# One layer of a state-space mixer and an FFN: each engine's pieces of a round in another order

**Profile.** How to read it: one execution, slowest core, us unless ns; L and a number is a source line. 1 busy time by engine, 2 the same in 40 slices (tenths; PEclk the granted TensorE clock), 3 DMA queues, 4 the chain that set the end, 5 groups by cost and what they waited for, 6 DMA issues and landing times.

```text
span 1173.9 us, 20456 instructions
## 1 busy us (share of the span) xinstructions
PE 1046.5 (89%) x7541; PEld 687.4 (59%) x7541; DVE 952.6 (81%) x1989; ACT 716.2 (61%) x1265; POOL 638.7 (54%) x894
## 2 busy tenths in 40 slices
PE   4687899999999999989999999998999999999977
PEld 3264465565656566565656656565665656565653
DVE  7878789787888978788887978797897879788742
ACT  3654665748475674847566584757657484765633
POOL 6553274654637375564737465473746646373653
PEclk9997899999999999999999999999999999999988
DMA  6000000000000000000010100000010000000000
GB/s 174 1 1 1 19 6 32 1 16 22 10 28 6 32 1 21 17 11 28 5 33 1 37 1 10 28 6 32 6 33 1 11 28 10 28 6 15 1 19 18
DMA packets 24675, 22.16 MB, mean 19 GB/s; under 512 B 5352, under 2 KB 24064, under 8 KB 24576
## 3 DMA queue, kind: packets, MB, share of 16 engines
q1 hardware_dynamic: 24576, 20.84, 5.7%
HBM read 12.45 MB, written 8.39 MB: 18 GB/s over the span
## 4 chain that ended last, share of the span: by engine, by line
DVE 53%; ACT 18%; POOL 10%; PE 9%; issue 8%; DMA 1%; DVEq 0%; POOLq 0%; SPq 0%
DVE acc L971 15%; PE ps_f L1327 4%; ACT r L629 4%; DVE r L1047 4%; DVE xn L1039 3%; ACT ysq L610 3%; DVE yb L1009 3%; DVE xn L889 3%; ACT rT L633 2%; DVE dtw L936 2%; DVE Mb L981 2%; POOL hd L389 2%; DVE yg L1020 2%; DVE rT L1051 2%; ACT L602 2%
## 5 line engine op out<-in xcount | busy, mean ns | idle before, releaser
L424 POOL TENSOR_TENSOR rT<-r,rT 128x512 f16<-128x512 f32 x96 | 112.1, 1169 | 135.3 <-ACT rT L633 134.4
L1327 PE MATMUL ps_f<-xn2T,w_up 128*128 128x512 f16 x474 | 116.8, 383 | 22.8 <-DVE r L1047 22.1
L1426 PEld LDWEIGHTS ps_y<-tok,Mb 128*128 128x128 f32 x1024 | 126.0, 194 | 15.5 <-issue 8.2
L1047 DVE SCALAR_TENSOR_TENSOR r<-ps_f,r 128x512 f32<-128x512 f32 x79 | 54.0, 683 | 87.7 <-ACT r L629 51.7
L1426 PE MATMUL ps_y<-tok,Mb 128*128 128x64 f32 x1024 | 122.9, 274 | 0.0
L408 POOL TENSOR_TENSOR ygl<-yg,ygh 128x512 f16<-128x512 f32 x64 | 73.9, 1154 | 88.1 <-ACT ygh L614 88.1
L1327 PE MATMUL ps_t<-w_o,ygT 128*128 128x256 f16 x768 | 96.0, 275 | 28.2 <-DVE tok L995 24.8
L618 ACT ACTIVATE x2h<-xn 128x256 f16<-128x256 f32 x64 | 26.5, 415 | 129.2 <-DVE xn L1039 129.2
L1327 PEld LDWEIGHTS ps_t<-w_o,ygT 128*128 128x128 f16 x768 | 71.9, 100 | 52.2 <-DVE tok L995 33.6
L1488 PE MATMUL ps_f<-w_dn,rT 128*128 128x256 f16 x768 | 93.3, 276 | 2.8 <-ACT rT L633 2.3
L633 ACT ACTIVATE rT<-r 128x512 f16<-128x512 f32 x128 | 80.3, 628 | 17.1 <-DVE r L1047 17.1
(11 more groups left out here) (277 smaller groups left out, 2850.5 us busy)
## 6 DMA issues: line engine op xcount, KB each, us to landing
x_sb<-in_L_attn_u SPq DMA_DIRECT2D x16, 512.0 KB, 3.9
out<-ob SPq DMA_DIRECT2D x64, 128.0 KB, 1.7
tok<-in_L_attn_in_proj_w SPq DMA_DIRECT2D x1, 1280.0 KB
rT<-in_L_ffn_w_fc SPq DMA_DIRECT2D x1, 1024.0 KB, 7.9
rT<-in_L_ffn_w_proj SPq DMA_DIRECT2D x1, 1024.0 KB, 10.1
raw_out<-in_L_attn_out_proj_w SPq DMA_DIRECT2D x1, 512.0 KB, 5.4
raw_u<-in_L_ffn_u SPq DMA_DIRECT2D x1, 64.0 KB, 9.7
tok<-in_L_attn_in_proj_w SPq DMA_DIRECT2D x1, 8.0 KB
```

The lines of the kernel that those rows point to most:

```text
L424: nc.gpsimd.tensor_tensor(rT[:, LO, j], r2[:, j % 2], rT[:, HI, j], ALU.subtract).then_inc(rl_done, 1)
L1047: V.scalar_tensor_tensor(r2[:, j % 2], bank[:, :], 0.0, r[:, j % 2], ALU.max, ALU.mult).then_inc(r2_done, 1)
L1327: i = mm(ps, lhs(wp, xp, k), rhs(wp, xp, k), start=(a == 0 and k == 0), stop=(a == 2 and k == kk - 1))
L1426: i = mm(ps_y[:, h * HD:(h + 1) * HD], Mb[:, 2 * (c % 2) + h // 4, h % 4, :], Xdt[:, c % 2, h * HD:(h + 1) * HD], start=True, stop=True)
```

**Starting point.**

| | before |
|---|---|
| median of three runs | 1173.97 us |
| the profiled execution | 1175.66 us |
| its span | 1173.9 us |
| TensorE (PE) busy | 1046.5 us, 89% |
| VectorE (DVE) busy | 952.6 us, 81% |
| ScalarE (ACT) busy | 716.2 us, 61% |
| GpSimd (POOL) busy | 638.7 us, 54% |
| weight loads (PEld) busy | 687.4 us, 59% |
| mean granted TensorE clock | 0.981 |

**Reference program.**

```python
# mixer (8 heads of 64, state of 128)
zxbcdt = u @ in_proj_w.T                  # z 512, xBC 768, dt 8
xBC = silu(conv(xBC) + conv_b)            # four taps, each channel by itself
dt = softplus(dt + dt_bias); dA = exp(dt * A)
h = h * dA_t + x_t * (dt_t * B_t)         # a scan over the 512 tokens
y_t = h . C_t + D * x_t
y = norm_w * y * rsqrt(mean(y * y) + EPS) * silu(z)
mixer = y @ out_proj_w.T
# FFN (hidden 1024)
h = x @ (tern(w_fc) * scale).T + gate * (x @ v.T @ fast_b.T @ u.T)
r = max(h, 0)
ffn = (r * r) @ (tern(w_proj) * scale).T
x = x + mixer(layernorm(x)); x = x + ffn(layernorm(x))
```

**Modification.** The bodies of the four functions `round_` are written anew: the same pieces, each called as often as before with the same operands, in another order; the loops over the chunks are written out. A few semaphore waits between pieces stand elsewhere to fit the new order. The `hook` calls place the weight preparation of the first round. In the diff the removed lines are cut (they stand in the kernel above), and each added or kept line shows the new order.

```diff
@@ -430,43 +430,57 @@
     nc.gpsimd.tensor_tensor(ob[:, c % 2], ot[:, c % 2], x2[:, q, c], ALU.add).then_inc(ob_done, 1)
 def round_(s, q, ffn=True, nxt=True, hook=lambda k: None):
...
+    p = 1 - q
+    if ffn:
+        stats2(s - 1, 3)
         low2(s - 1, 2)
...
         low2(s - 1, 3)
+    if nxt:
+        input_stats(s + 1)
+    if ffn:
         relu_low(s - 1, 0)
...
         relu_low(s - 1, 1)
     x_state(s, q, 0)
+    if nxt:
+        input_low(s + 1)
+    hook(1)
+    x_state(s, q, 1)
     if ffn:
         relu_low(s - 1, 2)
+    decay_state(s, q, 1)
+    rms(s, 0)
+    add_skip(s, 1)
+    x_state(s, q, 2)
+    gate_low(s, 0)
+    if ffn:
         relu_low(s - 1, 3)
...
         relu_low(s - 1, 4)
...
+    decay_state(s, q, 2)
+    if ffn:
+        relu_low(s - 1, 5)
+    rms(s, 1)
+    add_skip(s, 2)
+    gate_low(s, 1)
+    rms(s, 2)
+    stats2(s, 0)
+    hook(2)
+    if ffn:
+        result(s - 1, p, 0)
+    low2(s, 0)
+    gate_low(s, 2)
+    add_skip(s, 3)
+    stats2(s, 1)
+    rms(s, 3)
+    low2(s, 1)
+    hook(3)
+    hook(4)
+    if ffn:
+        result(s - 1, p, 1)
+    gate_low(s, 3)
+    stats2(s, 2)
+    if ffn:
+        result(s - 1, p, 2)
+        result(s - 1, p, 3)
 def finish(s, q):
     low2(s, 2)
@@ -633,95 +647,104 @@
     nc.scalar.activation(rT[:, HI, j], r2[:, j % 2], ACT.Copy).then_inc(rh_done, 1)
 def round_(s, q, ffn=True, nxt=True, hook=lambda k: None):
+    p = 1 - q
     if ffn:
         gate_copy(s - 1, 3)
+    conv_init(s, 3)
+    conv_silu(s, 0)
+    if ffn:
         high2(s - 1, 2)
...
+    conv_init(s, 4)
     conv_silu(s, 1)
...
+    conv_silu(s, 2)
     if ffn:
         high2(s - 1, 3)
     conv_init(s, 5)
...
+    hook(0)
+    if ffn:
+        copy2(s - 1, p, 2)
+    conv_silu(s, 3)
     gate_silu(s, 0)
...
+    if ffn:
+        copy2(s - 1, p, 3)
+    b_copy(s)
     conv_silu(s, 4)
     conv_silu(s, 5)
+    if ffn:
+        relu(s - 1, 0)
+    gate_silu(s, 2)
+    gate_silu(s, 1)
     gate_silu(s, 3)
...
+    g_copy(s)
+    if ffn:
+        relu(s - 1, 1)
         relu_high(s - 1, 0)
...
     decay_matrix(s, 0, 0)
     decay_matrix(s, 0, 1)
     hook(0.5)
     if ffn:
+        relu(s - 1, 2)
+        relu_high(s - 1, 1)
+        relu(s - 1, 3)
+    if nxt:
+        input_high(s + 1)
+    state_copy(s)
+    if ffn:
         relu_high(s - 1, 2)
...
+    decay_matrix(s, 1, 0)
+    if ffn:
         relu(s - 1, 4)
         relu_high(s - 1, 3)
...
+    hook(1)
+    decay_matrix(s, 1, 1)
+    square(s, 0)
     if ffn:
         relu_high(s - 1, 4)
...
+    decay_matrix(s, 2, 0)
+    hook(1.5)
+    gate_high(s, 0)
+    decay_matrix(s, 2, 1)
+    if nxt:
+        input_copy(s + 1, HI)
+    if ffn:
+        relu(s - 1, 5)
+    if nxt:
+        input_copy(s + 1, LO)
+    gate_copy(s, 0)
+    square(s, 1)
+    if ffn:
+        relu(s - 1, 6)
+    decay_matrix(s, 3, 0)
+    if ffn:
+        relu_high(s - 1, 5)
+        relu(s - 1, 7)
+        relu_high(s - 1, 6)
+    if nxt:
+        dt_exp_abs(s + 1)
+    if ffn:
+        relu_high(s - 1, 7)
+    decay_matrix(s, 3, 1)
+    gate_high(s, 1)
+    square(s, 2)
+    hook(2)
+    gate_copy(s, 1)
+    high2(s, 0)
+    gate_high(s, 2)
+    if nxt:
+        conv_init(s + 1, 0)
+        conv_init(s + 1, 1)
+    copy2(s, q, 0)
+    gate_copy(s, 2)
+    hook(3)
+    square(s, 3)
+    if nxt:
+        decays(s + 1, p)
+    high2(s, 1)
+    gate_high(s, 3)
+    hook(4)
+    copy2(s, q, 1)
+    if nxt:
+        conv_init(s + 1, 2)
 def finish(s, q):
     gate_copy(s, 3)
@@ -1058,14 +1081,14 @@
 def round_(s, q, ffn=True, nxt=True, hook=lambda k: None):
     p = 1 - q
+    hook(1)
     if ffn:
         norm2(s - 1, p, 2)
     conv(s, 2, (1,), (0,))
+    conv(s, 2, (1,), (1,))
     if ffn:
         residual(s - 1, p, 3)
         moments(s - 1, p, 3)
...
         moments_sum(s - 1, p, 3)
     conv(s, 2, (2,))
     conv(s, 2, (3,), (0,))
@@ -1078,93 +1101,108 @@
         input_stats(s + 1, p)
     if ffn:
         relu_square(s - 1, 0)
+    if nxt:
+        input_norm(s + 1, p)
+    if ffn:
         relu_square(s - 1, 1)
...
     x_tokens(s, q, 0)
     weigh(s, 0, 0)
     weigh(s, 0, 1)
+    if ffn:
+        relu_square(s - 1, 2)
     skip(s, q, 0)
     if ffn:
         relu_square(s - 1, 3)
...
+    x_tokens(s, q, 1)
+    skip(s, q, 1)
+    weigh(s, 1, 0)
+    y_sum(s, 0)
+    from_state(s, q, 1)
     if ffn:
         relu_square(s - 1, 4)
...
+    x_tokens(s, q, 2)
+    weigh(s, 1, 1)
+    gated(s, 0)
+    skip(s, q, 2)
+    next_state(s, 1)
+    weigh(s, 2, 0)
+    weigh(s, 2, 1)
+    y_sum(s, 1)
+    hook(2)
+    if ffn:
+        relu_square(s - 1, 5)
+        relu_square(s - 1, 6)
+    residual(s, q, 0)
+    from_state(s, q, 2)
+    weigh(s, 3, 0)
+    if nxt:
+        dt_steps(s + 1, p, 0, 2)
+    hook(3)
+    if ffn:
+        relu_low(s - 1, 6)
+        relu_square(s - 1, 7)
+    if nxt:
+        dt_steps(s + 1, p, 2, 4)
+    gated(s, 1)
+    if nxt:
+        dt_steps(s + 1, p, 4, 5)
+    if ffn:
+        relu_low(s - 1, 7)
+    y_sum(s, 2)
+    moments(s, q, 0)
+    next_state(s, 2)
+    moments_sum(s, q, 0)
+    if nxt:
+        dt_steps(s + 1, p, 5, 6)
+        dt_steps(s + 1, p, 6, 7)
+    if ffn:
+        down_scale(s - 1, 0)
+    weigh(s, 3, 1)
+    gated(s, 2)
+    if nxt:
+        dt_steps(s + 1, p, 7, 8)
     from_state(s, q, 3)
...
+    if nxt:
+        dt_steps(s + 1, p, 8, 10)
+    norm2(s, q, 0)
+    if nxt:
+        dt_steps(s + 1, p, 10, 11)
+    if ffn:
+        down_scale(s - 1, 1)
+    x_tokens(s, q, 3)
+    skip(s, q, 3)
+    if nxt:
+        conv(s + 1, 0, (1,))
+    residual(s, q, 1)
+    moments(s, q, 1)
+    if nxt:
+        dt_steps(s + 1, p, 11, 14)
+        dt_steps(s + 1, p, 14, 17)
+    moments_sum(s, q, 1)
+    y_sum(s, 3)
     norm2(s, q, 1)
...
+    if nxt:
+        dt_steps(s + 1, p, 17, 19)
+        dt_steps(s + 1, p, 19, 20)
+        dt_steps(s + 1, p, 20, 21)
+    hook(4)
+    residual(s, q, 2)
     gated(s, 3)
     if nxt:
...
+        dt_steps(s + 1, p, 21, 23)
     if ffn:
         down_scale(s - 1, 2)
...
     moments(s, q, 2)
...
+    if nxt:
+        conv(s + 1, 0, (2,))
+    hook(5)
+    if nxt:
+        dt_steps(s + 1, p, 23, 25)
     moments_sum(s, q, 2)
...
+    if nxt:
+        conv(s + 1, 0, (3,))
     if ffn:
         down_scale(s - 1, 3)
...
 def finish(s, q):
     norm2(s, q, 2)
@@ -1500,110 +1538,116 @@
         pe.wait_ge(yT_copied, at(s - 1, NC, 3))
         out_product(s - 1, 3)
     project(s, 4)
...
     project(s, 5)
     project(s, 6)
...
+    if ffn:
+        transpose2(s - 1, 2)
+        pe.wait_ge(x2_done, at(s - 1, NC, 3))
+    if not ffn:
+        pe.wait_ge(dt_step, at(s, NDT, 24))
+    b_transpose(s)
+    project(s, 8)
     if ffn:
         pe.wait_ge(x2T_copied, at(s - 1, NC, 2))
         transpose2(s - 1, 3)
...
+    project(s, 7)
     if ffn:
         up(s - 1, p, 0)
     project(s, 9)
     if ffn:
...
         pe.wait_ge(x2T_copied, at(s - 1, NC, 3))
     g_product(s)
     if ffn:
...
+        up(s - 1, p, 1)
     hook(0)
     decay_logs(s, q, 0, 0)
     decay_logs(s, q, 0, 1)
     x_transpose(s, 0)
+    if ffn:
+        up(s - 1, p, 2)
     hook(0.5)
     if ffn:
         up(s - 1, p, 3)
+    decay_logs(s, q, 1, 0)
+    if ffn:
         up(s - 1, p, 4)
...
+    hook(1)
+    decay_logs(s, q, 1, 1)
+    x_transpose(s, 1, nxt)
+    state(s, 0)
+    intra(s, 0)
+    inter(s, 1)
+    x_transpose(s, 2, nxt)
+    decay_logs(s, q, 2, 0)
+    if ffn:
+        up(s - 1, p, 5)
+    hook(1.5)
+    if nxt:
+        pe.wait_ge(g_done, at(s, 1, 0))
+        input_transpose(s + 1, HI)
+    state(s, 1)
+    decay_logs(s, q, 2, 1)
+    intra(s, 1)
+    if nxt:
+        pe.wait_ge(xhT_copied, at(s + 1, 1, 0))
+        input_transpose(s + 1, LO)
+    hook(2)
+    if ffn:
+        up(s - 1, p, 6)
+    if nxt:
+        pe.wait_ge(xlT_copied, at(s + 1, 1, 0))
+    if not nxt:
+        pe.wait_ge(g_done, at(s, 1, 0))
+    gate_transpose(s, 0)
+    decay_logs(s, q, 3, 0)
+    inter(s, 2)
+    pe.wait_ge(xdt_done, at(s, 8, 5))
+    out_product(s, 0)
+    if ffn:
+        up(s - 1, p, 7)
+    if nxt:
+        pe.wait_ge(x2_done, at(s, NC, 0))
+        dt_product(s + 1)
+    hook(3)
+    state(s, 2)
+    x_transpose(s, 3, nxt)
+    intra(s, 2)
+    decay_logs(s, q, 3, 1)
+    if ffn:
+        down(s - 1, 0)
+        down(s - 1, 1)
+    inter(s, 3)
+    pe.wait_ge(yT_copied, at(s, NC, 0))
+    gate_transpose(s, 1)
+    if nxt:
+        project(s + 1, 0)
+        project(s + 1, 1)
+    pe.wait_ge(yT_copied, at(s, NC, 1))
+    transpose2(s, 0)
+    pe.wait_ge(xdt_done, at(s, 8, 7))
+    out_product(s, 1)
+    pe.wait_ge(x2T_copied, at(s, NC, 0))
+    gate_transpose(s, 2)
+    intra(s, 3)
+    if nxt:
+        pe.wait_ge(yT_copied, at(s, NC, 2))
+        cumulate(s + 1)
+    pe.wait_ge(x2_done, at(s, NC, 1))
+    out_product(s, 2)
+    hook(NC)
+    if ffn:
+        down(s - 1, 2)
+    if nxt:
+        project(s + 1, 2)
+        pe.wait_ge(dt_exp, at(s + 1, 3, 1))
+    if not nxt:
```

(200 more changed lines are left out.)

**Predicted.** TensorE's 62.80 us of a 67.56 us round was the floor, with waits between engines above it. Gains of 2.5 and 0.8 less 1.4 gave -1.9 us a round, -28 us in all: 1146 us, range 1120 to 1177.

**Effect.** The kernel now needs 6.5% less time.

The new order takes 1097.98 us (median of four, 1094.35 to 1100.76) against 1173.82 us before: a ratio of 0.9351, 95% interval 0.9319 to 0.9382, 75.8 us less. The forecast was 1146 us with a range down to 1120; the direction was right, the size far too small.

A forecast was written before the change was run, and what follows sets the result against it.

The forecast's parts named there:

- the sum of 1.9 us a round: Whole steady round: filled VectorE idle time and a shorter gating wait, less new in-order waits, make it 1.9 us shorter.
- 2.5 us for filled gaps of VectorE: Up products and squared relus: input norm, token scaling and weighings fill about 2.5 of VectorE's 5.15 us idle.
- 0.8 us for a wait of the gating: Round's end: step-size pieces and a residual fill the gating's 1.4 us wait for GpSimd's RMS steps, worth about 0.8 us.
- 1.4 us for new waits: Longer queues on GpSimd and ScalarE for relu low parts and last chunks, and a later chunk 3, cost 1.4 us a round.
- removes no work and adds none; it moves waits only: Whole round: engine work stays the same, so at most 67.56 - 62.80 = 4.8 us a round can be gained.
- The first gap: From 613.00 to 622.40, up products through one PSUM bank: VectorE works 4.25 of 9.40 us; about 2.5 us of idle filled.
- The strongest way to the other side: Chunk 3's late gating and low part stall TensorE's opening transpose 2.5 us, making 1183 us; chance of any slower result 0.20.
- The floor: Steady round: TensorE's busy time of 62.80 us, below which the round's length was not expected to go.
- the most that could be won: Steady round: 67.56 - 62.80 = 4.8 us a round, about 71 us over fifteen rounds.

**Why the direction was right and the size wrong.**

- The main cause: the new order takes nearly all of TensorE's waits out of the round. TensorE stood idle 4.76 us of a 67.56 us round before and 0.57 us of 62.53 us after; fourteen rounds gave 71.4 of the 74.9 us between the two profiled spans (the medians are 1173.82 and 1097.98 us). TensorE now carries 68% of the chain that ends last, against 9%.
- The waits had two sources, and the forecast saw one. Hand-offs in a bad place: with GpSimd's tile operations replaced by memsets that read no SBUF, so that they collide with nothing of VectorE's two-input work, the new order is still 33.6 us faster than the old (1079.35 against 1112.99 us). Collisions of VectorE and GpSimd: that replacement alone made the old order 62 us faster and the new one only 18.6 us. So about 42 of the 76 us are collisions that the new order avoids or hides; a small part of them may be that the memsets are somewhat shorter than what they replace (some 1.6 us of GpSimd's time a round), which no run separates.
- The step that failed is the sum of 1.9 us a round, made of 2.5 us for filled gaps of VectorE and 0.8 us for a wait of the gating, less 1.4 us for new waits; measured were 5.03 us. It priced gaps of VectorE, while the round is made longer by waits of TensorE. These were 4.65 us a round before: 1.45 behind squared relus, 1.3 behind the copy of a gated chunk, 1.25 behind a skip product, 0.65 behind two others. For the copy and the skip product the sum had no term. Both kinds are gone in the new order, and gone too in the old order with the memsets.
- Under the sum lies a premise that failed as well: the change "removes no work and adds none; it moves waits only". VectorE's busy time fell from 57.01 to 52.88 us a round for the same instructions, because instructions that read and write only SBUF are lengthened while GpSimd works on SBUF: two low parts of 512 columns took 2.88 us together beside GpSimd's subtraction and addition, and 1.28 us beside memsets. The sum had no term for this. A row of it was known before: an input norm of 2.21 us for four instructions of 256 columns, which takes 1.38 us after. It was read as work that fits a gap, not as work that was itself held up.
- The first gap was the right place, but no single size fits it. The forecast filled 2.5 us of the 5.15 us of VectorE's idle time there. The first part of the new order alone (everything up to the fifth up product, with the input norm between the first two squared relus and the chunk 0 weighings before the third) gave 1.6 us a round (1149.73 us). Added to the rest it gave 5.7 us a round: the rest alone was slower than before (1181.25 us, in part because TensorE's clock fell behind its longest wait), the rest with the input norm and its high and low part early was 40 us faster than that (1141.19 us), and the whole is 76 us faster than before. A price per gap, added up, could not have given this. What the early norm brought in that comparison is not VectorE's filled gap but that GpSimd makes the input's low part before the gating needs GpSimd: with the late norm the chain of waits ran through that low part to a 1.94 us stall of TensorE.
- The wait of the gating for GpSimd's RMS steps at the round's end, 1.4 us before and priced at 0.8, is gone in the new order. What that alone is worth no run shows.
- The 1.4 us for new in-order waits didn't come. The new queues do hold longer waits (one squared relu waits 2.87 us for ScalarE), but on VectorE, which is idle 9.65 us a round. TensorE's waits after are 0.3 us a round.
- The strongest way to the other side, a late chunk 3 that delays the transpose at the start of a round, didn't happen: after the change TensorE waits only for a copy of the next input and for a low part of the FFN's input, and never at that transpose.
- The floor was read too high. "TensorE's 62.80 us" included the modelled end of each last product before a wait: six products count 1.46 us, and the next piece starts 1.29 us after them when nothing is waited for. With five waits fewer a round TensorE's busy time fell to 61.96 us, and to 61.38 us with the memsets; the round went 0.27 us below what the forecast called the most that could be won.
- A shorter VectorE by itself is not the cause. Moving two low parts out of GpSimd's way in the old order took 2.1 us a round off VectorE's busy time and only 0.4 us off the round (1168.43 us); the rest of the new order alone took 3.3 us off it and the kernel became slower. Here collisions cost time only where no wait stood behind them to swallow what was saved.
- Open: the 43 us between the rest with the early norm (1141.19 us) and the whole (1097.98 us) were not split between the up products, the decay products and the other moves of the first part; and which of the collisions cost most was tried for one pair alone.

The Trainium skill, "SBUF — State Buffer", section "Who interferes with whom", says that a VectorE instruction with two SBUF inputs contends with a GpSimd instruction that reads SBUF and not with one that only writes it; its section "Summary: rules for kernel authors" adds that the second one to issue blocks until the first finishes. The low parts agree: 2.88 us beside GpSimd's subtraction and addition, 1.28 us beside memsets; the second of them took 1.75 us and ended 0.55 us after the addition that had started before it. The first section also says that VectorE in a 2-port performance mode contends with GpSimd, and that tensor_scalar, the norms' operation, can enter one. The norms agree as far as they show it: in the old order with memsets the second norm still took 0.70 us beside two of them and 0.40 us with GpSimd idle.

**What to carry to other kernels.**

On engines that work in order, price a new order from the engine that would be the bound without waits (here TensorE: its work of a round, some 61.4 us), and ask of each wait of that engine which queue held its signal back; gaps of the other engines don't add up. Before taking a busy time as fixed work, compare the means of one shape in different places: an SBUF-only VectorE instruction that took 1478 ns in one order and 662 ns in another was waiting for GpSimd inside its own bar. And try an order whole: here its two parts changed the time by -25 and +6 us alone and by -76 us together.

**What the runs showed of the hardware that was not expected.**

- The lengthening goes both ways and is large: with GpSimd's tile work replaced by memsets the old order took 62 of 1175 us less. A chain of five step-size operations of 128x32 took 477 ns each on average in the old order and 278 ns in the new, and GpSimd's scaling of the state 1.49 us on average against 1.04 us.
- A short stall of TensorE can cost twice. With the first part in the old order and only the rest in the new, TensorE stood 1.94 us for a copy (it had worked 1.91 of the last 3.85 us), and the six products that followed the transposes took 2.36 us from the first to the next piece instead of 1.29 us. The window over them shows the granted clock (the column after POOL) at 0.54 of full speed, so 1.2 instead of 2.4 GHz for nearly all of it:

```profile
572.35:575.60 3.25, 3.25 (x16) 1.75 (x17) 1.44 (x3) 1.53 (x2) 0.87 (x1) 0.54 0.01 3
```

With the input norm early the stall at that place was 0.80 us, the granted clock stayed at 1.00 and the same products took 1.29 us. Two stalls of 1.27 and 1.28 us in the kernel before left it at 1.00 too.
